# A graph layer with residual and layernorm on one core: GpSimd shifts outputs in place and ahead, and takes part of the final scalings

**Trace summary.** How to read it: one execution, slowest core, us unless ns; L and a number is a source line. 1 busy time by engine, 2 the same in 40 slices (tenths; PEclk the granted TensorE clock), 3 DMA queues, 4 the chain that set the end, 5 groups by cost and what they waited for, 6 DMA issues and landing times.

```text
span 441.9 us, 6736 instructions
## 1 busy us (share of the span) xinstructions
PE 401.8 (91%) x1912; PEld 336.4 (76%) x1912; DVE 356.6 (81%) x827; ACT 236.3 (53%) x481; POOL 126.8 (29%) x160
## 2 busy tenths in 40 slices
PE   8999999999999999999999999999999997555640
PEld 8887888888888888888888888888888886445630
DVE  3788697878787878787878787878788489999995
ACT  5536254545454545454545454545452406899995
POOL 0040524040404040404040403030300005999960
PEclk9999999999999999999999999999999999989785
DMA  7920743525252525252525252525252754899998
GB/s 296 362 105 1 268 162 142 190 96 190 95 190 95 190 95 190 95 190 95 190 95 190 95 190 95 190 95 190 95 190 95 274 213 188 295 415 426 425 420 292
DMA packets 13260, 85.09 MB, mean 193 GB/s; under 512 B 1600, under 2 KB 1600, under 8 KB 3392
## 3 DMA queue, kind: packets, MB, share of 16 engines
q1 hardware_dynamic: 10944, 68.18, 40.6%
q0 software_dynamic: 2304, 16.78, 10.7%
HBM read 68.18 MB, written 16.78 MB: 192 GB/s over the span
## 4 chain that ended last, share of the span: by engine, by line
PE 79%; DVE 15%; issue 2%; DMA 2%; ACT 1%; DVEq 0%; POOLq 0%; POOL 0%; SPq 0%
PE bank L769 27%; PE bank L771 26%; PE bank L770 26%; DVE arena L732 7%; DVE arena L747 5%; DMA arena<-adj_t_dram 2%; DVE alo L497 1%; DVE arena L673 1%; PE bank L776 0%; DVE xlo L497 0%; ACT router_rows L472 0%; DVE row_stats L740 0%; PE bank L900 0%; ACT arena L448 0%; DVE bn_parts L585 0%
## 5 line engine op out<-in xcount | busy, mean ns | idle before, releaser
L769 PE MATMUL bank<-ahi,xhi 128*128 128x512 f32 x256 | 101.5, 396 | 0.5 <-DVE alo L497 0.5
L771 PE MATMUL bank<-ahi,xlo 128*128 128x512 f32 x256 | 99.9, 390 | 0.0
L770 PE MATMUL bank<-alo,xhi 128*128 128x512 f32 x256 | 99.7, 389 | 0.0
L769 PE MATMUL bank<-thi,whi 128*128 128x512 f32 x240 | 93.6, 390 | 0.0
L771 PE MATMUL bank<-thi,wlo 128*128 128x512 f32 x240 | 93.5, 389 | 0.0
L770 PE MATMUL bank<-tlo,whi 128*128 128x512 f32 x240 | 93.4, 389 | 0.0
L263 POOL DMA_DIRECT2D arena<-w_dram x16 | 9.2, 576 | 265.0 <-issue 265.0
L377 ACT ACTIVATE thi<-bank 128x512 fp32r<-128x512 f32 x64 | 37.7, 596 | 79.3 <-PE bank L771 78.8
L536 DVE TENSOR_TENSOR tlo<-bank,thi 128x512 fp32r<-128x512 f32 x64 | 43.5, 687 | 29.4 <-ACT thi L377 29.4
L497 DVE TENSOR_TENSOR xlo<-arena,xhi 128x512 fp32r<-128x512 f32 x64 | 42.4, 718 | 27.9 <-ACT xhi L346 22.8
L366 ACT ACTIVATE whi<-arena 128x512 fp32r<-128x512 f32 x60 | 32.9, 620 | 56.7 <-DMA arena<-w_dram 56.7
(11 more groups left out here) (96 smaller groups left out, 537.7 us busy)
## 6 DMA issues: line engine op xcount, KB each, us to landing
arena<-x_dram SPq DMA_DIRECT2D x32, 1024.0 KB, 4.8
arena<-w_dram POOLq DMA_DIRECT2D x16, 1024.0 KB, 5.1
arena<-adj_t_dram SPq DMA_DIRECT2D x15, 1024.0 KB, 4.8
out_dram<-arena SPq DMA_DIRECT2D x13, 1024.0 KB, 8.3
out_dram<-arena SPq DMA_DIRECT2D x12, 256.0 KB, 3.4
router_rows<-router_dram SPq DMA_DIRECT2D x1, 1026.0 KB, 11.8
arena<-adj_t_dram SPq DMA_DIRECT2D x2, 512.0 KB, 7.1
gamma_beta<-gamma_beta_dram SPq DMA_DIRECT2D x1, 16.0 KB, 8.4
```

The costliest lines, as they stand in the source:

```text
L769: nc.tensor.matmul(dst, shi, mhi, start=start, stop=False)
L770: nc.tensor.matmul(dst, shi, mlo, start=False, stop=False)
L771: return nc.tensor.matmul(dst, slo, mhi, start=False, stop=stop)
```

**Timings so far.**

| | us |
|---|---|
| profiled execution, its own time | 443.74 |
| span of its trace | 441.9 |
| warm-up on TensorE ends, first product begins | 9.29, 9.45 |
| last projection ends | 362.8 |
| coefficients of the first two batches ready | 366.9 |
| first row operation of VectorE (L732) begins | 370.50 |
| last scaling of a chunk ends (L761) | 437.94 |
| VectorE busy in the span | 356.6 (81%) |
| ScalarE busy | 236.3 (53%) |
| GpSimd busy | 126.8 (29%) |

**Reference program.**

```python
scores = x.mean(axis=1) @ router_w + router_b        # x, adj: (16, 512, 512)
top1 = jnp.argmax(scores, axis=-1)                    # one of 4 experts for each batch
support = jnp.einsum('bnh,bhk->bnk', x, expert_w[top1])
out = jnp.einsum('bnm,bmk->bnk', adj, support)
# mean and var of each column of out over all batches of one expert
y = (out - mean[top1][:, None, :]) * rsqrt(var[top1][:, None, :] + 1e-5) * gamma + beta
z = x + relu(y)
result = (z - z.mean(-1)) / sqrt(z.var(-1) + 1e-5)    # each row of 512
```

**Change tried.** The final scaling of each chunk goes to VectorE, ScalarE or GpSimd by a list (`scaled_by`); GpSimd shifts in place, in each output's own slot, up to five batches ahead; the shifted first two batches and some rows of x go to other slots. Coefficients are made in two halves (chunks 0 and 1, then 2 and 3), by VectorE, ScalarE and GpSimd in turn. The operand `nmr` (minus mean over deviation) comes from VectorE for all three engines, and GpSimd's two small operations for each batch are gone. The last batch takes its roots and reciprocals in pairs. At the start x and adjacency of batch 0 are loaded in three parts each, in turn, and TensorE's warm-up has 17 rounds for 22.

```diff
+        scaled_by = ["VVPA" if p % 2 else "VPPA" for p in range(B - 4)] + ["VPPA", "VPPP", "VPPV", "VPVA"]
@@ sync: start, loads and stores of rows
-            sp.dma_start(slot(x_stage), x_by4[0]).then_inc(loaded_x0, 16)
-            for t in range(2):
-                sp.dma_start(slot(a_stage, 2 * t, 2), adj_by4[0, :, t * 2 * H:(t + 1) * 2 * H]).then_inc(loaded_a0[t], 16)
+            for t, (c, n) in enumerate(((0, 1), (1, 1), (2, 2))):
+                cols = slice(c * H, (c + n) * H)
+                sp.dma_start(slot(x_stage, c, n), x_by4[0, :, cols]).then_inc(loaded_x0[t], 16)
+                sp.dma_start(slot(a_stage, c, n), adj_by4[0, :, cols]).then_inc(loaded_a0[t], 16)
...
-            for p in range(2, B - AHEAD):
-
-                sp.wait_ge(aff_p, C * (p - 1))
-                load_rows(p + AHEAD)
-                store_rows(p - 2)
+            for p in range(8, B):
+
+                sp.wait_ge(turned, C * (p - 7))
+                load_rows(p)
+                if p >= 11:
+                    store_rows(p - 11)
@@ gpsimd
             def affine(p):
-                q, j = p % 2, order[p]
-                pool.wait_ge(turned, C * (p - 1))
-                for c in range(C):
-                    nc.gpsimd.tensor_scalar(slot(T0 + q, c), slot(OUT0 + j, c), abb[:, 0, c, j:j + 1], abb[:, 1, c, j:j + 1],
+                j = order[p]
+                for c in chunks:
+                    nc.gpsimd.tensor_scalar(slot(OUT0 + j, c), slot(OUT0 + j, c), coef(0, c, j), coef(1, c, j),
                                             ALU.mult, ALU.add).then_inc(aff_p, 1)
...
-            for j in range(B):
-                if j + 2 < B:
-                    affine(j + 2)
-                negative_means(j)
-                if j:
-                    over_deviations(j - 1)
+            def final(p):
+                q = p % 2
+                pool.wait_ge(nmr_done, p + 1)
+                for c in range(C):
+                    if scaled_by[p][c] == "P":
+                        y = slot(row_slot(p), c)
+                        nc.gpsimd.tensor_scalar(y, y, rs[q][:, c:c + 1], nmr[q][:, c:c + 1], ALU.mult, ALU.add).then_inc(fin_p, 1)
+
+            for h in range(2):
+                spread(h)
+                pool.wait_ge(spread_done, h + 1)
+                affine(2, range(2 * h, 2 * h + 2))
+                affine(3, range(2 * h, 2 * h + 2))
+
+            scaled = 4
+            for p in range(B):
+                for ahead in range(scaled, min(B, p + max(4, 6 - p // 3))):
+                    affine(ahead)
+                    scaled = ahead + 1
+                final(p)
@@ scalar
+            root(0)
             act.wait_ge(coef_done, 1)
-            affine(0)
-            affine(1)
+            affine(0, 0)
+            affine(0, 1)
+            affine(1, 0)
+            affine(1, 1)
+            root(1)
+            act.wait_ge(coef_done, 2)
+            affine(0, 3)
+            affine(1, 3)
@@ vector
+            for h in range(2):
+                last_sums(h)
+                coefficients(h)
+            dve.wait_ge(coef_done, 2)
+            affine(0, 2)
+            affine(1, 2)
...
                 dve.wait_ge(sd_done, p + 1)
                 if p >= 2:
-                    dve.wait_ge(fin_a, FIN_ACT * (p - 1))
+                    dve.wait_ge(fin_a, finals("A", p - 2))
+                    dve.wait_ge(fin_p, finals("P", p - 2))
                 nc.vector.reciprocal(rs[q][:, :], sd[q][:, :]).then_inc(rs_done, 1)
...
-                for c in range(FIN_DVE):
-                    nc.vector.tensor_scalar(slot(row_slot(p), c), slot(row_slot(p), c), nm[q][:, c:c + 1], rs[q][:, c:c + 1],
-                                            ALU.add, ALU.mult).then_inc(fin_done, 1)
+                nc.vector.scalar_tensor_tensor(nmr[q][:, :], s1[q][:, :], -1.0 / H, rs[q][:, :], ALU.mult,
+                                               ALU.mult).then_inc(nmr_done, 1)
+                dve.wait_ge(nmr_done, p + 1)
+                for c in range(C):
+                    if scaled_by[p][c] == "V":
+                        y = slot(row_slot(p), c)
+                        nc.vector.tensor_scalar(y, y, rs[q][:, c:c + 1], nmr[q][:, c:c + 1], ALU.mult, ALU.add).then_inc(fin_v, 1)
@@ tensor
-            warm_up(22)
+            warm_up(17)
...
+            for p in range(B):
+                turn(p)
```

More of the change, by code:

```diff
@@ L105, in build @@
         std = sb("expert_std", [P, E, C])
-        ab = sb("scale_shift", [P, E, 2, C])
-        abb = sb("scale_shift_of_batch", [P, 2, C, B])
+        ab = sb("scale_shift", [P, 2, E, 2, C // 2])
+        abb = sb("scale_shift_of_batch", [P, 2, 2, C // 2, B])
         eps = sb("eps", [P, 1])
-        minus_share = sb("minus_share", [P, C])
-        row_stats = sb("row_stats", [P, 6, 2, C])
-        s1, nm, ssq, sd, rs, nmr = ([row_stats[:, t, q] for q in range(2)] for t in range(6))
+        row_stats = sb("row_stats", [P, 5, 2, C])
+        s1, ssq, sd, rs, nmr = ([row_stats[:, t, q] for q in range(2)] for t in range(5))
         weight = xsum[:, 0:2 * E * B].rearrange("p (s e b) -> p s e b", s=2, e=E)
@@ L125, in build @@
         loaded_router, loaded_bn = sem("loaded_router"), sem("loaded_bn")
-        loaded_x0 = sem("loaded_x0")
-        loaded_a0 = [sem(f"loaded_a0_half{t}") for t in range(2)]
+        loaded_x0 = [sem(f"loaded_x0_part{t}") for t in range(3)]
+        loaded_a0 = [sem(f"loaded_a0_part{t}") for t in range(3)]
         loaded_x1, loaded_a1 = sem("loaded_x1"), sem("loaded_a1")
@@ L151, in build @@
         summed = sem("summed")
-        nm_done, sq_done, sd_done, rs_done = sem("nm_done"), sem("sq_done"), sem("sd_done"), sem("rs_done")
-        nmr_done = sem("nmr_done")
-        fin_done, fin_a = sem("fin_done"), sem("fin_a")
+        sq_done, sd_done, rs_done, nmr_done = sem("sq_done"), sem("sd_done"), sem("rs_done"), sem("nmr_done")
+        fin_v, fin_a, fin_p = sem("fin_v"), sem("fin_a"), sem("fin_p")
         stored = sem("stored")
-        AFF_DVE = (2, 3)
+        RING0 = 4
         RECIP_AT = 3
         FIRST = 2
-        FIN_DVE = 3
-        FIN_ACT = C - FIN_DVE
         BY_CHUNK = 3
@@ L168, in row_slot, with scaled_slot, coef, finals @@
         def row_slot(p):
-            return X0 + p - 2 if p >= 2 else OUT0 + B - 2 + p
+            if p < 2:
+                return OUT0 + B - 2 + p
+            return (X0 + p - 2 if p < 6 else T0 + p - 6 if p < 8 else RING0 + p - 8 if p < 10 else OUT0 + p - 10)
+        def scaled_slot(p):
+            return RING0 + p if p < 2 else OUT0 + order[p]
+        def coef(s, c, j):
+            return abb[:, c // 2, s, c % 2, j:j + 1]
+        scaled_by = ["VVPA" if p % 2 else "VPPA" for p in range(B - 4)] + ["VPPA", "VPPP", "VPPV", "VPVA"]
+        def finals(engine, p, chunks=C):
+            return sum(row.count(engine) for row in scaled_by[:p]) + scaled_by[p][:chunks].count(engine)
         block = ctx.enter_context(nc.Block())
@@ L204, in store_rows @@
             def store_rows(p):
-                sp.wait_ge(fin_done, FIN_DVE * (p + 1))
-                sp.wait_ge(fin_a, FIN_ACT * (p + 1))
+                for engine, done in (("V", fin_v), ("A", fin_a), ("P", fin_p)):
+                    if finals(engine, p):
+                        sp.wait_ge(done, finals(engine, p))
                 sp.dma_start(out_by4[order[p]], slot(row_slot(p))).then_inc(stored, 16)
@@ L220, in _ @@
             load_rows(3)
-            sp.wait_ge(o_full, C * (B - 1))
-            load_rows(6)
-            load_rows(7)
             sp.wait_ge(o_full, C * B)
-            load_rows(4)
-            load_rows(5)
-            for p in range(2, B - AHEAD):
-                sp.wait_ge(aff_p, C * (p - 1))
-                load_rows(p + AHEAD)
-                store_rows(p - 2)
-            for p in range(B - AHEAD - 2, B - BY_CHUNK):
+            for p in range(4, 8):
+                load_rows(p)
+            for p in range(8, B):
+                sp.wait_ge(turned, C * (p - 7))
+                load_rows(p)
+                if p >= 11:
+                    store_rows(p - 11)
+            for p in range(B - 11, B - BY_CHUNK):
                 store_rows(p)
@@ L239, in _ @@
                 for c in range(C):
[L240 to L243, removed]
+                    engine = scaled_by[p][c]
+                    sp.wait_ge({"V": fin_v, "A": fin_a, "P": fin_p}[engine], finals(engine, p, c + 1))
                     sp.dma_start(out_by4[order[p], :, c * H:(c + 1) * H], slot(row_slot(p), c)).then_inc(stored, 16)
@@ L314, in negative_means @@
[L314 to L329, removed]
@@ L331, in _, with spread @@
-            pool.wait_ge(share_set, 1)
-            pool.wait_ge(coef_done, 2)
-            for j in range(B):
-                if j + 2 < B:
-                    affine(j + 2)
-                negative_means(j)
-                if j:
-                    over_deviations(j - 1)
+            def spread(h):
+                n = E * C * (B - FIRST)
```

(156 more changed lines are left out.)

44 lines of the change are left out of this document (5 added, 39 removed).

**Effect.** Slower: a run takes 0.79% more time than it did.

The changed kernel takes 448.12 us (median of 4, 447.82 to 448.81) beside 444.47 us for the kernel before (median of 4): ratio 1.0079, 95% interval 1.0067 to 1.0091. It is slower by 3.65 us.

The account below looks back on a forecast made before the run. The row stage, with VectorE, ScalarE and GpSimd all near full, was to run at ScalarE's 3.87 us a batch; 444.4 - 0.5 + 0.8 - 3.4 was written as 441.5, taken as 441.2 us, between 438.5 and 444.8.

Parts of the forecast that it names:

- the prediction's sum: Whole kernel: 444.4 - 0.5 (start) + 0.8 (coefficients) - 3.4 (row stage), written as 441.5 us; the last store unchanged.
- a shorter row stage: Behind the last projection: 3.4 us less, from ScalarE's idle time (2), one scaling (0.8) and two roots (0.6).
- VectorE loses about half of its scalings: Row stage: VectorE gives up about half its scalings, while ScalarE still makes 3.87 us a batch.
- GpSimd's operations would stretch beyond 0.90 us: Row stage, strongest way to the other side: 82 GpSimd operations at 920 ns, 75 us, VectorE's reciprocals waiting, about 446 us.
- The start: First microseconds: products begin near 7.4 us instead of 9.45; second batch still waits for its adjacency; 0.5 us kept of 2.
- The coefficients: Before the row stage: halved chain about 2.7 us longer, fewer early shifts win back 1.9, first row operation 0.8 us later.
- The last stores: End of the kernel: the last store takes as long as before.
- The chance of 0.68 for faster: Whole kernel: faster by over 0.3% at 0.68, within 0.3% at 0.18, slower by over 0.3% at 0.14.
- the other terms: Outside the row stage: start 0.5 us won, coefficients 0.8 us lost, last store unchanged.

**Why the prediction was wrong.**

The forecast was 441.2 us, faster; measured were 448.12 us, 3.65 us slower than before. (The terms of the prediction's sum add up to 441.3 us; it wrote 441.5.) Of the 3.65 us, 2.5 are the new start and the halved coefficients: with both put back the kernel took 445.62 us. What the prediction set against them, a shorter row stage, did not come.

**The main cause.** The row stage did not get shorter, although VectorE gave up half of its final scalings: 67.73 us in the trace against 67.44. VectorE is its pace, and what it gave up came back as time in which it is held by GpSimd. A scaling of VectorE that takes 0.55 us alone takes 0.92 to 0.99 us when a GpSimd operation is under way or waiting as it comes up (17 of the 24), and the new operand, four elements a row, mostly takes 0.39 to 0.48 instead of 0.15. So 22 scalings and 15 operands took 24.6 us, where 45 scalings had taken 25.2. With all of GpSimd's operations cut to 16 of 512 columns (in the kernel whose start and coefficients were as before, 445.62 us), scalings took 0.54 us, the row stage fell from 68.3 to 62.1 us and the kernel to 439.86 us. One batch of the changed kernel, from its timeline:

```profile
388.66 3.18 POOL L320 TENSOR_SCALAR arena<-arena,scale_shift_of_batch 128x512 f32<-128x512 f32 x4
388.97 0.08 DVE L763 DVE_READ_ACCUMULATOR arena<-bank,arena 128x1 f32 x1
388.97 0.47 DVE L778 SCALAR_TENSOR_TENSOR row_stats<-row_stats 128x4 f32<-128x4 f32 x1
389.47 0.99 DVE L784 TENSOR_SCALAR arena<-arena,row_stats 128x512 f32<-128x512 f32 x1
```

And one of the kernel before:

```profile
393.32 1.51 DVE L747 TENSOR_SCALAR arena<-arena,row_stats 128x512 f32<-128x512 f32 x3
393.58 0.36 POOL L321 TENSOR_TENSOR row_stats<-row_stats,minus_share 128x4 f32<-128x4 f32 x1
...
393.90 0.20 POOL L329 TENSOR_TENSOR row_stats<-row_stats 128x4 f32<-128x4 f32 x1
...
394.07 3.48 POOL L311 TENSOR_SCALAR arena<-arena,scale_shift_of_batch 128x512 f32<-128x512 f32 x4
```

Before, a small GpSimd operation waited for the row sums, so GpSimd came back to its shifts only when VectorE was in the middle of three scalings. VectorE made the three in 1.51 us, and GpSimd paid (its four shifts took 3.48 us, 3.01 undisturbed). The change took these small operations away and let GpSimd run ahead without a pause; now it is GpSimd that is found at work, and VectorE, on the path, that waits. The order before was not perfect either: 8 of its 49 scalings took 0.74 to 1.06 us, most of them in the first batches. That the moment counts, with the amount of work the same, is shown by one pair of kernels, both with GpSimd's shift in place and three scalings a batch on VectorE. With GpSimd at work through the scalings, or let go 0.06 to 0.14 us behind the start of the first, 452.49 us; with its start behind VectorE's first scaling of the batch (and one batch shifted for each batch of rows), 446.33 us. The amount counts too: the kernel that took 452.49 us took 445.62 with 26 of its 50 scalings given to GpSimd. That the small operations gave this order in the kernel before is read from its trace; no run took them away alone. The Trainium skill, "SBUF — State Buffer", section "SBUF: two separate sides", states that GpSimd shares a pair of ports with VectorE's operations that have two SBUF inputs or run in a two-port mode, under an exclusive lock, which goes for the whole instruction to whoever starts first. The trace agrees. In the batch above the operand came up at 388.97 us, during a GpSimd operation that ended at 389.43, and ended with it. The scaling came up at 389.47, 0.06 us behind the start of GpSimd's next, and ended at 390.46, 0.28 us behind that operation's end. VectorE's row operations, which read one operand from PSUM, stay at 0.674 and 0.675 us.

**Which step failed.** The prediction took 3.4 us off the row stage: ScalarE would set its pace at 3.87 us a batch, since VectorE had lost half of its scalings. ScalarE's operations did keep their lengths (0.708 and 0.800 us), but it did not set the pace: from 410 us on VectorE's batches took 3.9 us with one scaling and 4.8 with two. The failed step is "VectorE loses about half of its scalings", counted at their length in the trace before, without asking who had waited for whom there, and with nothing put down for the operand that VectorE now makes (5.8 us in the trace, 2.4 undisturbed). With GpSimd's operations cut short the stage was paced as predicted: VectorE waited 4.9 us for ScalarE's roots, and the stage of 62.06 us is 3.88 us a batch. Contention was looked for on the wrong side: the prediction feared that GpSimd's operations would stretch beyond 0.90 us and that the reciprocals would wait for them, 446 us. They took 0.79 (shifts) and 0.88 us (scalings), and VectorE's reciprocals had no idle time before them.

**The start.** It expected half a microsecond won from smaller first loads and a shorter warm-up. With the start alone put back the kernel took 446.94 us, so it costs 1.2 us. The first product did come at 7.87 us instead of 9.45, and the wait for the second batch's adjacency was named rightly; but the prediction took that load to land when it had. It landed 2.8 us later (ScalarE begins on it at 20.03 for 17.26): only 85 GB/s were moved in the first 5 us against 205, and the queue issued it at 6.44 us instead of 3.50. How much of that comes from shorter runs and how much from the longer queue was not separated.

**The coefficients.** It expected the first row operation 0.8 us later for halving their chain. In the traces it is 2.1 us later, counted from the last projection. The chain is 3.4 us longer where 2.7 were counted, and three of its small operations took 0.47 to 0.69 us behind GpSimd's first shifts instead of 0.17 to 0.19; and early shifts, for which 1.9 us were taken off, gave 1.3. With the coefficients alone in one piece the kernel took 446.69 us, 1.4 us less. The pause also dropped TensorE's clock to 0.50 from 374 to 378 us, which the prediction had not seen; a longer warm-up held it at 1.00, but the kernel took 447.92 us, 0.2 less, so that drop cost next to nothing.

**The last stores.** The prediction let them take as long as before. In the traces the end comes 5.04 us behind the last scaling, against 3.96. The stores by chunk begin at 435.46 instead of 429.89, when the transfers of the last three batches come together (DMA share 1.03 from 436 us). The same gap is 5.1 us in the kernel with start and coefficients put back, and 3.88 us in both kernels in which no final scaling is GpSimd's: it goes with the shared scalings, and which part of them makes it was not tried.

The chance of 0.68 for faster rested on the row stage, as the other terms added up to a loss of 0.3 us. The range of 438.5 to 444.8 us had just room for no gain there (444.7 us by the other terms), but not for a start and coefficients that cost 1.2 and 1.4 us as well.

**What to carry to other kernels.**

Before work moves from VectorE to GpSimd, or GpSimd is set free to run ahead, look in the timeline at which of the two is already at work when the other's operation comes up, and add the rest of that operation to whoever is on the path. A small wait that looks like waste can be what keeps the pace-setting engine first: moving GpSimd's start behind VectorE's first scaling of each batch was worth 6.2 us. An engine that is let go by the operation just before such a row comes up early enough to break into it. A kernel's first loads are in one queue with the second batch's, so a sooner start on the first is to be set against the landing of the next.

**What the runs showed of the hardware that was not expected.**

- Whether a run of VectorE scalings is broken up by a waiting GpSimd operation goes by tenths of a microsecond. Where GpSimd came up 0.64 us behind the start of three scalings they took 1.46 us, as without it, while GpSimd's four went from 3.01 to 3.54 us; where it came up 0.14 or 0.06 us behind it they took 1.76 and 2.30 us. GpSimd's own run held against small operations: four of its operations took 3.03 us, undisturbed, while VectorE's small operations beside them took 0.47 to 0.69 us instead of 0.17 to 0.19.
- What VectorE pays does not go by its operation's size: four elements a row lost 0.32 us in most batches (0.47 for 0.15) and once 0.54 (0.70, in the kernel with start and coefficients as before), 512 lost 0.43 (0.98 for 0.55).
- TensorE at half clock behind a pause of 3.7 us stretched the first rows from 0.61 to 0.85 us each, and the kernel was hardly the slower for it (0.2 us).
